# Layer 1's first feed-forward matmul in three fp16 passes, with finer gelu steps and a conditioning weight loaded in halves

### What is the reference?

```python
# layer 0
tp = swiglu(cond @ w_t1 + b_t1) @ w_t2 + b_t2            # 1024 wide
shift1, scale1, shift2, scale2 = split(tp, 4)
h = rmsnorm(x, g1) * (1 + scale1) + shift1
x = x + mha_with_rope(h)                                  # qkv 256x768, output 256x256
h = rmsnorm(x, g2) * (1 + scale2) + shift2
x = x + swiglu(h @ w_fc + b_fc) @ w_fo + b_fo             # 256x2048, 1024x256
# layer 1
mod = silu(cond) @ ada_w.T + ada_b                        # 1536 wide: shift, scale, gate, twice
h = layernorm(x) * (1 + scale_msa) + shift_msa
x = x + gate_msa * masked_mha(h)
h = layernorm(x) * (1 + scale_mlp) + shift_mlp
h = gelu_tanh(h @ fc1_w.T + fc1_b) @ fc2_w.T + fc2_b      # 256x1024, 1024x256
x = x + gate_mlp * h
```

### What was edited?

The first feed-forward matmul of layer 1 uses the three fp16 passes that layer 0 uses. Its weight is rounded by ScalarE in four pieces of 512 columns, placed before the `hi` copies of the last attention (`a11`), and GpSimd forms the low part behind `a11.pow`; both go into the buffers of layer 0's split weight. `h` of the two layer-1 feed-forwards is split in the same way (`h_hi`, `h_lo`).

In `g11` each half step of 256 columns of the matmul has a bank of its own out of three and its own signal; the gelu runs in three steps of 512 and two of 256 columns, and the steps have four buffers instead of two. The residual of `f10` moves ahead of `g11`'s gelu on VectorE, and the addition of bias to the input of `g11` waits until `g11` is normalised.

The weight of `t2` is loaded in two halves by columns, the first ahead of the qkv weight, the second behind it, with a matmul, an eviction and a transpose for each half; `t1`'s weight is loaded first of all. The transposes of the layer-1 conditioning (`adat`) move from the first scores behind the last `a00.turn`. On GpSimd `b00.xb` moves behind `a01.sin`. The other moves in the lists of order are left out below.

```diff
--- before.py
+++ after.py
@@ ORDER, PE: end @@
-        f10.fo.3 g11.turn_x.0 g11.fc.0 g11.fc.1 g11.fc.2 g11.fc.3 g11.fo.0 g11.fo.1 g11.fo.2 g11.fo.3
+        b11.proj.1 f10.fo.0 f10.fo.1 f10.fo.2 f10.fo.3 g11.turn_x.0 g11.fc.0 g11.fc.1 g11.fc.2 g11.fc.3
+        g11.fo.0 g11.fo.1 g11.fo.2 g11.fo.3 g11.fo.4
@@ ORDER, ACT: last two attentions, end @@
+        b10.exp.11 w10.whi.0 w10.whi.1 w10.whi.2 w10.whi.3 a11.hi.0 a11.hi.1 a11.v.0 a11.keep.0 a11.keep.2
-        f10.tanh.2 f10.tanh.3 g11.h.0 g11.xs.0 g11.xs.1 g11.sq.0 g11.sq.1 g11.tanh.0 g11.tanh.1 g11.xs.2
-        g11.xs.3 g11.sq.2 g11.sq.3 g11.tanh.2 g11.tanh.3
+        f10.sq.2 f10.sq.3 b11.o.0 b11.o.1 f10.tanh.2 f10.tanh.3 g11.h.0 g11.xs.0 g11.sq.0 g11.xs.1 g11.sq.1
+        g11.tanh.0 g11.xs.2 g11.sq.2 g11.tanh.1 g11.xs.3 g11.sq.3 g11.sq.4 g11.tanh.2 g11.tanh.3 g11.tanh.4
@@ ORDER, Pool @@
-        c00.bias.0 a00.pow.0 a00.sin.0 a00.sin.1 w00.wlo.0 w00.wlo.1 a01.pow.0 b00.xb.0 w00.wlo.2 w00.wlo.3
-        a01.sin.0 a01.sin.1 b01.xb.0 f00.pow.0 f00.xb.0 b10.xb.0 a10.pow.0 f01.pow.0 f01.xb.0 b11.xb.0
-        a11.pow.0 f10.pow.0 f10.xb.0 g11.pow.0 g11.xb.0
+        c00.bias.0 a00.pow.0 a00.sin.0 a00.sin.1 w00.wlo.0 w00.wlo.1 a01.pow.0 w00.wlo.2 w00.wlo.3 a01.sin.0
+        a01.sin.1 b00.xb.0 b01.xb.0 f00.pow.0 f00.xb.0 b10.xb.0 a10.pow.0 f01.pow.0 f01.xb.0 b11.xb.0
+        a11.pow.0 w10.wlo.0 w10.wlo.1 w10.wlo.2 w10.wlo.3 f10.pow.0 f10.xb.0 g11.pow.0 g11.xb.0
...
@@ -319,6 +321,25 @@
 
             return FC_STEPS[0] * min(job, SEQS) + FC_STEPS[1] * max(job - SEQS, 0)
 
+        def g_bank(m):
+
+            return (pS[0], pS[1], pT)[m % 3][:, 0:TOK]
+
+        def g_piece(n):
+
+            if n < FC_STEPS[1] - 1:
+                cols, ms = slice(0, 2 * TOK), slice(2 * n, 2 * n + 2)
+            else:
+                m = n + FC_STEPS[1] - 1
+                cols, ms = slice((m % 2) * TOK, (m % 2 + 1) * TOK), slice(m, m + 1)
+            step = ms.start // 2
+            place = "g" if step < 2 else "f"
+            return work[place][:, step % 2, cols], xs[place][:, step % 2, cols], ms
+
+        def part_of(stream, job):
+
+            return SEQS + 1 if stream == "g" else job
+
         def gelu_base(job):
 
             return FC_STEPS[1] * max(job - SEQS, 0)
@@ -353,17 +374,19 @@
             def load_plain(name, layer):
                 load(weights[name, layer][:], a[f"{name}{layer}"].rearrange("(k p) n -> p k n", p=P), f"{name}{layer}_in")
 
+            load(w_t1, a["t1"].rearrange("(k p) n -> p k n", p=P), "t1_in")
             load(cond[:], a["cond"].rearrange("(k p) s -> p k s", p=P), "cond_in")
             load(b_col[:], a["b_col"], "cols_in")
-            load(w_t1, a["t1"].rearrange("(k p) n -> p k n", p=P), "t1_in")
             sp.wait_ge(sem("bias_cleared"), 1)
             for r in 0, ROWS // 2:
                 load(bias32[r:r + 2], a["b_qkv"], "bias_in")
             load_x(0)
             for k in range(KT):
-                load(w_t2[k], a["t2"][k * P:(k + 1) * P, :], f"t2_{k}_in")
+                load(w_t2[k][:, 0:2 * D], a["t2"][k * P:(k + 1) * P, 0:2 * D], "t2_0_in")
             for k in range(KT):
                 load_rows("qkv", 0, k, 0, 3 * D)
+            for k in range(KT):
+                load(w_t2[k][:, 2 * D:4 * D], a["t2"][k * P:(k + 1) * P, 2 * D:4 * D], "t2_1_in")
             load(rope[:], a["rope"].rearrange("(t p) c -> p t c", p=P), "rope_in")
             load(w_ada, a["ada"].rearrange("(k p) n -> p k n", p=P), "ada_in")
             load(mask8[:], a["mask"], "mask_in")
@@ -425,12 +448,19 @@
                         sem("bias_split"), 1)
 
                     pool.wait_ge(sem("bias_split"), 1)
+                elif kind == "wlo" and layer:
+                    pool.wait_ge(sem("fc0_hi"), 4 + n + 1)
+                    k, cols = n // 2, slice(n % 2 * 2 * D, (n % 2 + 1) * 2 * D)
+                    pool.tensor_tensor(fc_lo[:, k, cols], weights["fc", 1][:, k, cols], fc_hi[:, k, cols],
+                                       ALU.subtract).then_inc(sem("fc0_split"), 1)
                 elif kind == "wlo":
                     pool.wait_ge(sem("fc0_hi"), n + 1)
                     k, cols = fc_chunk(n)
                     pool.tensor_tensor(fc_lo[:, k, cols], stage[k][:, cols], fc_hi[:, k, cols], ALU.subtract).then_inc(
                         sem("fc0_split"), 1)
                 elif kind == "xb":
+                    if stream == "g":
+                        pool.wait_ge(sem("g_xn"), TT)
 
                     src = source["a" if stream == "b" else "f", layer][s]
                     if stream == "b":
...
@@ -470,6 +500,11 @@
                     elif kind == "t1tanh":
                         act.wait_ge(sem("t1_made"), 1)
                         act.activation(t1_tanh[:], t1[:, 2:4], ACT.Tanh, scale=0.5).then_inc(sem("t1_tanh"), 1)
+                elif kind == "whi" and layer:
+                    act.wait_ge(sem("fc1_in"), 16 * KT)
+                    act.wait_ge(sem("f_fc"), fc_base(SEQS))
+                    k, cols = n // 2, slice(n % 2 * 2 * D, (n % 2 + 1) * 2 * D)
+                    act.activation(fc_hi[:, k, cols], weights["fc", 1][:, k, cols], ACT.Copy).then_inc(sem("fc0_hi"), 1)
                 elif kind == "whi":
                     act.wait_ge(sem(f"stage{n}_in"), 16)
                     k, cols = fc_chunk(n)
@@ -488,9 +523,11 @@
                     act.wait_ge(sem(f"{stream}_turned"), KT * job + 1)
                     act.wait_ge(sem(f"mods{layer}_made"), 2 if (stream, layer) == ("a", 0) else 4)
                     m = mods[:, s, layer, 0 if stream == "a" else 4:]
-                    if (stream, layer) == ("f", 0):
-
-                        act.activation(h_hi[:, 0], turned["f"][0][:, 0:TOK], ACT.Identity,
+                    if stream == "g":
+                        act.wait_ge(sem("f_fc"), fc_base(SEQS + 1))
+                    if stream in "fg":
+
+                        act.activation(h_hi[:, 0], turned[stream][0][:, 0:TOK], ACT.Identity,
                                        bias=m[:, 2:3], scale=m[:, 0:1]).then_inc(sem("f_hi"), 1)
                     act.activation(h[stream][:, 0], turned[stream][0][:, 0:TOK], ACT.Identity,
                                    bias=m[:, 2:3], scale=m[:, 0:1]).then_inc(sem(f"{stream}_h0"), 1)
@@ -553,6 +590,14 @@
                                    bias=half_gate_b[:, n:n + 1]).then_inc(sem(f"{stream}_tanh"), 1)
                     act.activation(xs[stream][:, n % 2, 0:TOK], fc_bank[stream][n % 2][:, TOK:2 * TOK], ACT.Identity,
                                    bias=b_col[:, FC0_B + HT + n:FC0_B + HT + n + 1]).then_inc(sem(f"{stream}_gate"), 1)
+                elif kind == "xs" and stream == "g":
+                    if n == 2:
+                        act.wait_ge(sem("f_hid"), fc_base(SEQS + 1))
+                    for j in range(2):
+                        act.wait_ge(sem("g_fc"), 2 * n + j + 1)
+                        act.activation(xs["g" if n < 2 else "f"][:, n % 2, j * TOK:(j + 1) * TOK],
+                                       g_bank(2 * n + j), ACT.Identity,
+                                       bias=b_col[:, FC1_B + 2 * n + j:FC1_B + 2 * n + j + 1]).then_inc(sem("g_xs"), 1)
                 elif kind == "xs":
                     act.wait_ge(sem(f"{stream}_fc"), fc_base(job) + n + 1)
                     if n >= 2:
@@ -561,6 +606,16 @@
                         act.activation(xs[stream][:, n % 2, j * TOK:(j + 1) * TOK], fc_bank[stream][n % 2][:, j * TOK:(j + 1) * TOK],
                                        ACT.Identity, bias=b_col[:, FC1_B + 2 * n + j:FC1_B + 2 * n + j + 1]).then_inc(
                                            sem(f"{stream}_xs"), 1)
+                elif kind == "sq" and stream == "g":
+                    w, x_, ms = g_piece(n)
+                    act.wait_ge(sem("g_xs"), ms.stop)
+                    act.activation(w, x_, ACT.Square,
+                                   scale=GELU_A ** 0.5).then_inc(sem("g_sq"), 1)
+                elif kind == "tanh" and stream == "g":
+                    w, x_, ms = g_piece(n)
+                    act.wait_ge(sem("g_arg"), n + 1)
+                    act.activation(w, w, ACT.Tanh, scale=GELU_C).then_inc(
+                        sem("g_tanh"), 1)
                 elif kind == "sq":
                     act.wait_ge(sem(f"{stream}_xs"), 2 * gelu_base(job) + 2 * (n + 1))
                     act.activation(work[stream][:, n % 2], xs[stream][:, n % 2], ACT.Square, scale=GELU_A ** 0.5).then_inc(
...
@@ -619,10 +674,10 @@
                     dve.tensor_tensor(widened(act_wide), repeated(t1_act[:]), repeated(t1[:, 0:2]), ALU.mult).then_inc(
                         sem("t1_act"), 1)
                 elif kind == "t2e":
-                    rows_out(pX[0], 2, "t2_mm", "t2_rows")
+                    rows_out(pX[0], 1, "t2_mm", "t2_rows", n)
                 elif kind == "mods0":
-                    dve.wait_ge(sem("t2_turned"), 1)
```

(115 more changed lines are left out.)

90 lines of the change are left out of this document (47 added, 43 removed).

### Where does the old version spend its time?

The page is one execution under the profiler, slowest core; times in us unless marked ns, Lnnn a source line. Parts: engine busy times, 40 slices in busy tenths (PEclk is TensorE's granted clock), DMA queues, the critical chain, the costliest instruction groups (busy, mean ns, idle before and its releaser), DMA issues.

```text
span 212.2 us, 3614 instructions; the slowest of 8 cores (209.2 to 212.2 us)
## 1 busy us (share of the span) xinstructions
PE 186.3 (88%) x1373; PEld 116.2 (55%) x1373; DVE 135.6 (64%) x341; ACT 112.7 (53%) x225; POOL 37.1 (18%) x40
## 2 busy tenths in 40 slices
PE   1578788979979999998998999989887999898984
PEld 0233443324556676674565777644553457587873
DVE  7143659784669999625368997633499814783464
ACT  2112492698256477724375561566836688701760
POOL 7412244032972000012030000210003000030000
PEclk9999999699999999999999999999999699999999
DMA  4999992000097300000000000000000000000002
GB/s 36 322 280 324 330 321 88 0 3 2 0 297 234 117 3 0 3 2 0 0 0 3 0 3 0 0 5 0 2 0 3 0 3 0 0 0 0 3 0 99
DMA packets 7314, 13.15 MB, mean 62 GB/s; under 512 B 1272, under 2 KB 4860, under 8 KB 7298
## 3 DMA queue, kind: packets, MB, share of 16 engines
q1 hardware_dynamic: 7298, 12.93, 19.5%
HBM read 12.40 MB, written 0.53 MB: 61 GB/s over the span
## 4 chain that ended last, share of the span: by engine, by line
PE 64%; DVE 11%; ACT 11%; issue 5%; POOL 5%; DMA 3%; SPq 0%; ACTq 0%; DVEq 0%; POOLq 0%
PE pF L1079 10%; PE pF L942 10%; PE pS L922 8%; PE pV L1021 7%; PE pX L1009 5%; ACT probs L539 4%; PE pF L922 4%; DVE neg_max L803 3%; DMA probs<-in_t 3%; PE pS L994 3%; PE pT L922 2%; PE pS L981 2%; POOL w_fc_lo L431 2%; POOL rope_s L458 2%; PE pX L1087 2%
## 5 line engine op out<-in xcount | busy, mean ns | idle before, releaser
L539 ACT ACTIVATE probs<-pX 128x512 f32<-128x512 f32 x64 | 35.6, 601 | 15.5 <-PE pX L1009 15.2
L803 DVE TENSOR_REDUCE neg_max<-pS 128x2 f32<-128x512 f32 x44 | 29.4, 684 | 5.8 <-PE pS L994 5.1
L1079 PE MATMUL pF<-w_fo,hidden 128*128 128x256 f32 x96 | 22.2, 384 | 0.0
L1009 PE MATMUL pX<-qT,kT 64*128 64x256 f16 x128 | 19.5, 283 | 2.8 <-ACT probs L539 1.1
L1021 PE MATMUL pV<-probs,v_ones 128*32 128x256 f32 x256 | 18.5, 410 | 1.1 <-ACT probs L539 0.9
L1079 PEld LDWEIGHTS pF<-w_fo,hidden 128*128 128x128 f32 x96 | 17.8, 190 | 3.1 <-issue 0.8
L994 PE MATMUL pS<-kT,qT 64*128 64x256 f16 x88 | 16.0, 285 | 1.6 <-DVE neg_max L803 0.9
L922 PE MATMUL pS<-w_qkv,h_a 128*128 128x512 f32 x32 | 15.9, 618 | 0.0
L450 POOL TENSOR_TENSOR xb<-x,gate 128x512 f32<-128x512 f32 x4 | 5.1, 1268 | 56.7 <-DVE x L714 56.7
L1009 PEld LDWEIGHTS pX<-qT,kT 64*128 64x128 f16 x128 | 6.5, 95 | 13.6 <-ACT probs L539 6.9
L552 ACT ACTIVATE hidden<-pF,half_gate_b 128x256 f32<-128x256 f32 x16 | 7.6, 474 | 11.8 <-PE pF L942 11.6
(11 more groups left out here) (174 smaller groups left out, 364.0 us busy)
## 6 DMA issues: line engine op xcount, KB each, us to landing
w_fc<-in_fc SPq DMA_DIRECT2D x4, 512.0 KB, 10.5
w_fo<-in_fo SPq DMA_DIRECT2D x2, 1024.0 KB, 13.2
w_qkv<-in_qkv SPq DMA_DIRECT2D x4, 384.0 KB, 10.4
hidden<-in_ada SPq DMA_DIRECT2D x1, 1536.0 KB, 14.5
probs<-in_fc SPq DMA_DIRECT2D x2, 512.0 KB, 14.2
gate<-gates_dram SPq DMA_DIRECT2D x2, 512.0 KB, 4.7
probs<-in_t SPq DMA_DIRECT2D x1, 512.0 KB, 5.8
x<-in_x SPq DMA_DIRECT2D x2, 256.0 KB, 9.9
```

Of the source, the lines that this page charges most:

```text
L539: act.activation(probs[:, n % PRING].rearrange("p k t -> p (k t)"), pX[n % 2][:, :], ACT.Exp, scale=SCALE).then_inc(sem("b_exp"), 1)
L803: dve.tensor_reduce(neg_max[:, t, 2 * p + e:2 * p + e + 3:2], tiles(use_bank(("score", n))[:, :]), AX.X, ALU.max, negate=True).then_inc(se ...
L1009: ins = pe.matmul(pX[n % 2][:, k * TOK:(k + 1) * TOK], kT[s][rows, n // 2, k * P:(k + 1) * P], qT[s][rows, n // 2], start=True, stop=True)
L1079: ins = pe.matmul(pF[t][:, 0:D], hid["f"][:, k, t * P:(t + 1) * P], weights["fo", layer][:, k], start=(k == 0), stop=(k == HT - 1))
```

### How fast was the old version?

| | |
|---|---|
| median of 3 runs | 213.97 us (213.3 to 214.01) |
| profiled execution, its own time | 213.93 us |
| span of its slowest core, which the profile shows | 212.2 us (cores 209.2 to 212.2) |
| TensorE busy | 186.3 us, 88% |
| VectorE busy | 135.6 us, 64% |
| ScalarE busy | 112.7 us, 53% |
| GpSimd busy | 37.1 us, 18% |
| chain that ended last | TensorE 64%, VectorE 11%, ScalarE 11%, issue 5%, GpSimd 5%, DMA 3% |

### What happened to the run time?

Slower: a run takes 0.54% more time than it did.

The changed kernel takes 214.79 us (median), the kernel before 213.27; the ratio is 1.0054, with a 95% interval of 1.0029 to 1.0079. By that ratio it is slower, by about 1.2 us.

What follows compares the result with a forecast made beforehand. The prediction took TensorE to bound the part from the last attention to the end. Its terms, -1.3 - 1.4 - 1.5 + 0.7 = -3.5 us, gave 210.5 us, 8 in 10 between 208.4 and 212.5.

Steps and rivals of the forecast that it cites:

- Layer 1's feed-forward of sequence 0: First feed-forward matmul of layer 1, sequence 0: fp16 passes instead of fp32 save 1.3 us, exponentials between steps possibly limiting.
- Layer 1's feed-forward of sequence 1: Feed-forward of layer 1, sequence 1: fp16 passes, finer gelu and four buffers save 1.4 us, the second matmul limiting.
- The weight split and the later bias addition: Both on GpSimd, the split with as many elements as layer 0's 4.21 us pair: slow VectorE, cost 0.7 us.
- The warned-of case: Strongest way to no gain: split's 4.21 us wholly on the last attention's path, start's gain lost in waits; 215.5 us.
- The start: Second conditioning matmul: half a weight in front lets layer 0 begin up to 2.3 us earlier; counted 1.5 us less.
- The other three steps: The two layer-1 feed-forward savings, 1.3 and 1.4 us, and the 0.7 us cost of weight split and later bias addition.
- the third of them: The slowing of VectorE by the weight split and the later bias addition on GpSimd, counted as 0.7 us more.

### Why was the prediction wrong?

The forecast was 210.5 us, four steps added to the time before; measured were 214.79 us. The main cause of the measured 0.54% is TensorE's clock at the start. The changed kernel leaves TensorE idle while it waits for the conditioning and the two halves of its second weight (`t2`), and on seven of eight cores the matmuls behind the waits run, in part or whole, at the lower of its two levels. So the four steps of layer 0's first qkv matmul took 8.78 us (median) instead of 7.07: 1.71 of the 2.32 us by which they ended later. With nine more warming matmuls, which compute nothing, and nothing else moved they took 7.08 and ended at 22.59 us instead of 25.06, and the kernel went from a ratio of 1.0054 to 0.9983. The opposite test agrees: the kernel before, robbed of ten warming matmuls, took 219.01 us against 216.02, and on its first four cores, in the runs in which their granted clock stayed at 0.98 or above, the median span grew from 210.25 to 213.15 us.

**Layer 1's feed-forward of sequence 0: 1.3 us less, from three fp16 passes.** Right. From the begin of its first matmul to that of its second it took 13.64 us instead of 14.98. The prediction held back part of what the matmuls save because the exponentials on ScalarE might become the limit; in the chain it is ScalarE's gelu, its bias additions and squares, that stands there.

**Layer 1's feed-forward of sequence 1: 1.4 us less, from the passes and the finer gelu.** Right. From the transpose to the last residual it took 16.14 us (7.68 + 8.46) instead of 17.51. The second matmul's own length was the limit, as forecast; with four buffers ScalarE no longer waits for a product before it takes the next step.

**The weight split and the later bias addition: 0.7 us more.** Of the right sign, but too small. By the medians the stretch from the first qkv to layer 1's feed-forward grew from 145.93 to 146.43 us, and with the start as before to 147.03. But in the kernel before, the granted clock fell to 0.50 for a while within this stretch on five of the eight cores, and in the changed kernel on one. On the cores where it stayed at 1.00 the stretch grew from 144.93 to 146.42 us, by 1.5. The last attention, where the split runs, has 0.37 of that; 0.8 lies between the second and the third qkv of the program (40.66 to 41.47 us), ahead of the split, and what causes it was not tried. The profile shows how the split reaches VectorE (the changed kernel's slowest core, first GpSimd and then VectorE; start us, us, engine line op):

```profile
145.90 4.50 POOL L454 TENSOR_TENSOR w_fc_lo<-w_fc,w_fc_hi 128x512 f16<-128x512 f32 x4 [4.29 <-ACT w_fc_hi L507]
```

```profile
144.32 0.19 DVE L838 TENSOR_SCALAR q_rows<-valid 128x16 f16<-128x16 f32 x1
...
149.38 1.07 DVE L838 TENSOR_SCALAR q_rows<-valid 128x16 f16<-128x16 f32 x1
...
150.34 0.19 DVE L839 TENSOR_SCALAR k_rows<-valid 128x16 f16<-128x16 f32 x1
```

A tiny VectorE step takes 1.07 us beside the GpSimd subtraction, and its like 0.19 as that ends (150.40); the same step had taken 0.19 at 144.32, before the subtraction began. The Trainium skill, "SBUF — State Buffer", section "Who interferes with whom", says that these two engines share one pair of ports, held exclusively; these rows agree. The warned-of case, with the split's 4.2 us wholly on the path, did not come.

**The start: 1.5 us less.** Wrong, and this is the step that failed: it cost 2.32 us. The prediction read TensorE's 1.18 us idle before the second conditioning matmul as a wait for its weight, and let half the weight in front, with half the matmul, begin layer 0 earlier. On the core it read from, that was the wait (the weight landed at 13.08 us, the matmul began at 13.17); but on four of the eight cores TensorE was not idle there at all, as the warming matmuls ran up to it. Three things stood in its place.

1. The half weight gained little: it landed at 11.1 us instead of 12.0 for the whole one, and its matmul began at 11.53 us instead of 12.16 (medians), on four cores at 11.99 to 12.32. On the slowest core the queue moved 222 GB/s between 8 and 12 us, where it had moved 316; why was not tried. And the weight was not the only wait: the change also put the statistics of `x` ahead of the conditioning on ScalarE's and VectorE's lists, and where `x` landed late, the activated conditioning was late too. On two cores it was ready at 11.84 and 12.17 us (10.82 and 10.52 before), over half a microsecond behind the half weight. What this move costs by itself was not tried.
2. The second half of the weight stood behind the qkv weight on the queue, and its matmul ahead of qkv on TensorE's list. So the first qkv began at 16.19 us instead of 15.68, and how late depended on the core: it ended between 20.85 and 26.64 us, where before the cores lay between 22.06 and 23.68. Since the time is that of the slowest core, this spread counts by itself. Over the timed runs the median core of the changed kernel lost only 0.25 us of span (210.25 against 210.0), and the slowest 0.95 (212.15 against 211.2). The spread is also what the added warming does not cure: with it the median core took 208.0 us and the slowest 210.4; with the start put back alone it was 208.45 and 209.7.
3. The clock, which the prediction had no term for. With the half matmul moved behind the first qkv step, qkv began 1.2 us earlier, and the kernel still took 214.50 us, since on five of the eight cores the four records of its first step then took 3.78 us instead of 1.98.

The trace's records of the granted clock (1.00 is 2.4 GHz, 0.50 is 1.2 GHz) show how it came about. On three of the seven slowed cores it stood at 1.00 from 7.6 to 9.6 us on and fell to 0.50 at 11.8 to 14.5 us, while TensorE sat idle ahead of a half of the conditioning matmul, for 2.6 to 4.0 us, or within 0.7 us of that; it rose again at 18.6 to 21.3. On the other four the first record of 1.00 stands only at 17.9 to 21.3 us. On the one core whose four steps took 7.08 us it stands at 8.6 us, and no fall follows at the start.

Where there is no record, the level can be read from the warming matmuls, of 512 columns each. On the slowest core of the changed kernel four of them took 1.91 us, the one alone 0.63: about 0.43 us from one to the next, 1.2 GHz. With the added warming, on the same core, the four ahead of the second half took 1.03 us, the last of them about 0.38: 0.22 us from one to the next, 2.4 GHz. The Trainium skill, "TensorE: Matmul & The Clock Gate", section "Wait — 56ns, not 53.3ns?", gives 426.7 and 215.7 ns for 512 columns at the two levels; the trace agrees. The same page of the Trainium skill, "TensorE: Matmul & The Clock Gate", section "What's actually happening", says that a gate passes only part of the clock unless TensorE has been busy; both runs that changed only the warming agree (7.08 us for the qkv steps with more of it, 8.8 to 10.0 us on four cores without it).

The other three steps together had the right sign and about two thirds of the size: forecast were 2.0 us less, and with the start alone put back the kernel took 212.02 us against 213.17, a ratio of 0.9937 (0.9909 to 0.9964), 0.8 to 1.9 us less. The missing part fits the third of them, which was counted too small.

### What carries over to other kernels?

Matmuls that compute nothing can be part of the critical path: before a start is rearranged, see what TensorE does in each new gap, and whether it still runs at its higher level behind it. An earlier load gains nothing if a later piece of it, further back on the queue, stands ahead of the main work on an engine's list. Where the slowest of several cores is the metric, a wait for a DMA costs by its spread over the cores, and not only by its median.

### What was not expected of the hardware?

The column of the granted clock can hide the lower level. It reads 1.00 from 18 to 22 us on the slowest core, while four fp32 records of 512 columns took 3.39 us there and 1.98 directly after: that core has no clock record before 21.3 us. On three other cores the column does show it, on one of them 0.50 from 12 to 16 us. So it has to be read core by core, and where it is silent, from the distance of equal matmuls.

The gap itself is cheap and what follows is not. In the kernel before without its warming, the first qkv began about 1.2 us later (16.91, median of four cores, against 15.68, median of eight in the kernel before), of which 0.86 is the slower second conditioning matmul, and its four steps then took 2.3 us more (9.38 against 7.07).
